# One first transfer, shorter small-operation runs, last probabilities scaled on GpSimd, and a second lowered head group in the second causal attention

## The chip, the cores and the metric

The kernel runs on the 8 cores of one Trainium2 chip. Each core takes 2 of the 16 batches, and no core waits for another. The metric is the device time in microseconds (us) of the slowest core. Engines are named as in the profile: PE (TensorE, matrix products; PEld is its weight load), DVE (VectorE), ACT (ScalarE), POOL (GpSimd), SP (the engine that only issues transfers here).

## What is computed

The input x is 16 batches of 128 tokens by 128 channels, the context 120 keys of 96 channels per batch. Six blocks add to a residual stream, each behind a layer norm:

```python
x = x + L0_attn(norm(x))                 # 16 heads of 8, causal, ALiBi slopes
x = x + L0_xattn(norm(x), ctx)           # 16 heads of 8 over 120 keys, then a 2-layer relu MLP
x = x + L0_ffn(norm(x))                  # top 2 of 16 experts on a hyperboloid, and a shared one
x = x + L1_attn(norm(x))                 # causal again, own layer norm, a gate per key
x = x + L1_xattn(norm(x), ctx)           # 16 heads of 64 over 120 keys ("the last attention")
x = x + L1_ffn(norm(x))                  # top 1 of 4 experts, gelu, final layer norm
```

The third block is the one with many small steps. With y the origin, and for each chosen expert's output o and weight w in turn, it makes `z = y + w*o; y = z / sqrt(-inner(z, z))`, where `inner` is minus the square of column 0 plus the squares of the others, and column 0 of every output is `sqrt(1 + sum of its squares)`.

## The kernel before, in words

A core keeps its two batches as two slots, 0 and 1, with separate buffers and four banks of PSUM (512 columns each) apiece. For each engine there is a table of named steps per slot, and a string of zeros and ones, `ORDER`, that says which slot's next step the engine takes. So each engine runs one fixed list of instructions, in which the two slots interleave; semaphores (`ev[...]`) let a step wait for a step of another engine, and whatever stands behind a waiting instruction waits as well.

Names used below, with the lines of the kernel before:

- **Start.** SP issues all loads in a row (lines 265 to 285), ACT two more (356, 357). `x_in` of slot 0 and of slot 1 are two transfers of 64 KB, the float32 identity and head masks a third (66 KB). `stats_of` (574 to 582) takes mean and variance of a slot, POOL raises the variance to the power -1/2 (314), `norm` (587) makes `xn`. PE turns it over (873), ACT copies it out, `project` (885 to 888) makes q, k and v; `k_heads` (603) spreads the keys over heads; `mask_scores` (910) and `slope_scores` (916) put mask and slopes into the banks; `scores` (931) adds the products.
- **Shift.** A softmax subtracts the largest score of each head. For a group of four heads (a bank) DVE takes the maximum (624) and writes the shifted scores (625). For the one group named by `LOWERED` it takes only the negated maximum (622), and ACT does the subtraction, a head at a time (396). PE turns the group over (941), ACT exponentiates (403), PE mixes values (957). "The first shift" is the first line 624 of slot 0.
- **Experts.** `outputs` (PE, 1074) makes the chosen experts' outputs, `shared_output` and `outputs` on DVE (725, 731) add parts of them; then three lengths are taken one after the other, DVE making the argument and POOL the power (318 and 323).

```python
                    link(square_of(1))
                    dve.tensor_scalar(sm[s][:, 12:15], sm[s][:, 6:9], 1.0, None, ALU.add).then_inc(ev["otime_in"][s], 1)
```

`length_one` (752 to 762), `length_two` (766 to 770), `length_three` (774 to 777) and `hyperbolic_end` (781) follow, then `stats_of(4)`.
- **Keeping PE busy.** `keep_warm` (879) multiplies zeros; some of it waits for a named step (`inner`: the argument of a length).
- **The last attention.** `peak` (DVE, 786) takes negated maxima, `wide_exps` (ACT, 431) exponentiates 16 heads one by one with their sums, `share` (DVE, 792 and 794) takes the inverse of the sums and multiplies 480 columns by it, PE turns the group over (948), DVE or ACT copies it out (799, 438), PE mixes (1127) and projects (1134).
- **The last block** is `choose` (806 to 812), `mask_x` (817), `expert_hidden` (1161), gelu (514) and the output (993).

## Time and profile before

| | |
|---|---|
| runs | 147.43 us median of 3 (146.75 to 147.52) |
| the profiled execution | 147.86 us |
| its span on the slowest core (core 6) | 146.1 us |
| spans of the eight cores | 142.7 to 146.1 us |
| busy on core 6 | PE 121.7, DVE 95.4, ACT 71.2, POOL 20.6 us |
| chain that ended last, by engine | PE 44%, ACT 21%, DVE 19%, issue 7%, transfers 4%, POOL 2% |

The span runs from a core's first instruction to its last; the time is 1.8 us longer. PE's busy time counts matmuls of zeros. In the page's second part each digit is a fortieth of the span (3.65 us on core 6); `PEclk` is the clock that the throttle granted to PE, 9 for full (2.4 GHz) and 5 for half (1.2 GHz). No engine is busy throughout: the two slots' chains of dependent steps decide, and with them the place where each engine's list puts a step.

### The profile page before, as it was taken

How to read it: one execution, taken by the hardware profiler on the slowest of the kernel's cores; microseconds unless marked ns; L12 is line 12 of the kernel's file. 1: busy time of each engine (PE TensorE's matmuls, PEld its weight loads, DVE VectorE, ACT ScalarE, POOL GpSimd, SP SyncE). 2: the span in 40 equal slices, each digit the busy share in tenths (PEclk: the TensorE clock that was granted, in tenths of full speed). 3: DMA queues.
4: the chain of work that ended last, by engine and by line, in shares of the span. 5: the costliest groups of instructions: out<-in, count | busy, mean ns of one | idle time of the engine just before them, and what ended most of it. 6: DMA issues, size and time to landing. Idle time of an engine off the chain costs nothing.

```text
span 146.1 us, 2813 instructions; the slowest of 8 cores (142.7 to 146.1 us)
## 1 busy us (share of the span) xinstructions
PE 121.7 (83%) x1063; PEld 89.6 (61%) x1068; DVE 95.4 (65%) x319; ACT 71.2 (49%) x218; POOL 20.6 (14%) x40
## 2 busy tenths in 40 slices
PE   6279789997989998999495988969979887997880
PEld 2043358874766797988272525446968685895860
DVE  2353996689924648938886889795379975432512
ACT  3021487427965698336003115458379998402010
POOL 2193000110001100002351330001010002020101
PEclk9968999999999999999959599999999999999998
DMA  4899999940000000000000000000000000000000
GB/s 110 177 272 220 424 304 298 302 123 7 0 0 0 4 0 0 4 0 0 0 2 0 0 4 0 0 0 0 4 0 2 0 7 0 0 4 0 7 11 18
DMA packets 3261, 8.43 MB, mean 58 GB/s; under 512 B 592, under 2 KB 2000, under 8 KB 2896
## 3 DMA queue, kind: packets, MB, share of 16 engines
q1 hardware_dynamic: 2960, 7.73, 18.3%
q10 hardware_dynamic: 288, 0.52, 1.6%
q8 instruction: 8, 0.13, 0.4%
q14 instruction: 5, 0.04, 0.1%
HBM read 7.73 MB, written 0.13 MB: 54 GB/s over the span
## 4 chain that ended last, share of the span: by engine, by line
PE 44%; ACT 21%; DVE 19%; issue 7%; DMA 4%; POOL 2%; POOLq 0%; SPq 0%; DVEq 0%; ACTq 0%
ACT big L431 6%; PE banks L1074 5%; DMA x_in<-x_dram 4%; PE banks L931 4%; DVE big L625 3%; PE banks L941 3%; DVE top L624 3%; PE banks L1134 3%; PE banks L1161 3%; PE banks L1093 3%; ACT big L403 2%; PE banks L1098 2%; PE banks L957 2%; PE banks L910 2%; PE banks L993 2%
## 5 line engine op out<-in xcount | busy, mean ns | idle before, releaser
L314 POOL TENSOR_TENSOR rstd<-variance,powers 128x1 f32<-128x1 f32 x14 | 7.8, 558 | 92.3 <-DVE variance L582 90.0
L403 ACT ACTIVATE big<-banks 128x512 f32<-128x512 f32 (+1 forms) x24 | 13.5, 603 | 4.4 <-PE banks L941 4.2
L941 PE MATMUL banks<-const,big 128*128 128x128 f32 (+1 forms) x96 | 13.7, 278 | 1.1 <-ACT big L396 0.7
L624 DVE TENSOR_REDUCE top<-banks 128x4 f32<-128x512 f32 (+1 forms) x18 | 12.1, 672 | 3.6 <-PE banks L931 3.6
L941 PEld LDWEIGHTS banks<-const,big 128*128 128x128 f32 (+1 forms) x96 | 10.4, 140 | 5.2 <-ACT big L396 2.2
L625 DVE TENSOR_TENSOR big<-banks,top 128x512 f32<-128x512 f32 (+1 forms) x18 | 12.2, 680 | 0.6
L431 ACT ACTIVATE big<-banks,top 128x120 f32<-128x120 f32 x32 | 11.4, 438 | 1.5 <-DVE top L786 1.5
L1074 PE MATMUL banks<-big,weights 128*128 128x256 f32 x32 | 9.3, 443 | 0.0
L879 PE MATMUL banks<-zeros 128*128 128x512 bf16 x24 | 7.3, 408 | 2.2 <-DVE small L753 1.3
L1161 PE MATMUL banks<-big,weights 128*128 128x128 f32 x64 | 8.3, 282 | 0.8 <-DVE big L817 0.8
L431 ACT ACTIVATION_READ_ACCUMULATOR big<-banks,top 128x1 f32 x32 | 8.9, 285 | 0.0
L1027 PEld LDWEIGHTS banks<-xT,weights 128*128 128x128 f32 x64 | 8.4, 191 | 0.3
L373 ACT ACTIVATE xT<-banks 128x128 f32<-128x128 f32 x10 | 2.8, 277 | 11.8 <-PE banks L873 11.8
L1027 PE MATMUL banks<-xT,weights 128*128 128x128 f32 x64 | 8.4, 275 | 0.0
L1161 PEld LDWEIGHTS banks<-big,weights 128*128 128x128 f32 x64 | 7.8, 192 | 1.0 <-DVE big L817 1.0
L873 PE MATMUL banks<-const,xn 128*128 128x128 f32 x12 | 3.7, 312 | 5.2 <-DVE xn L587 5.2
L957 PE MATMUL banks<-big,v_ones 128*32 128x128 f32 (+1 forms) x192 | 7.5, 278 | 0.3 <-ACT big L403 0.2
L1074 PEld LDWEIGHTS banks<-big,weights 128*128 128x128 f32 x32 | 6.9, 225 | 1.3 <-issue 0.2
L396 ACT ACTIVATE big<-banks,top 128x128 f32<-128x128 f32 (+1 forms) x24 | 6.8, 372 | 1.0 <-DVE top L622 1.0
L931 PE MATMUL banks<-k_by_head,q_heads 32*128 32x512 f32 (+1 forms) x48 | 6.5, 612 | 0.7 <-ACT q_heads L380 0.7
L910 PE MATMUL banks<-const 128*128 128x512 bf16 x16 | 5.9, 460 | 1.3 <-ACT v_ones L387 0.6
L879 PEld LDWEIGHTS banks<-zeros 128*128 128x128 bf16 x29 | 2.9, 108 | 6.3 <-issue 2.1
(219 smaller groups left out, 272.2 us busy)
## 6 DMA issues: line engine op xcount, KB each, us to landing
weights<-weights_dram SPq DMA_DIRECT2D x1, 1801.0 KB, 13.4
weights<-weights_dram SPq DMA_DIRECT2D x1, 1410.0 KB, 22.3
weights<-weights_dram SPq DMA_DIRECT2D x2, 512.0 KB, 17.0
weights<-weights_dram SPq DMA_DIRECT2D x1, 768.0 KB, 10.5
const<-c_dram SPq DMA_DIRECT2D x1, 512.0 KB, 15.5
weights<-weights_dram SPq DMA_DIRECT2D x1, 449.5 KB, 8.0
row_parts<-dense_part_ SPq DMA_DIRECT2D x3, 128.2 KB, 20.6
weights<-weights_dram SPq DMA_DIRECT2D x1, 259.0 KB, 15.7
```

Source lines behind the costliest of these rows:

```text
L403: act.activation(probs[s][0:keys, 4 * T * g:4 * T * g + 4 * T], b[s][g][0:keys, :], ACT.Exp, scale=scale)\
L431: ins = act.activation(probs[s][:, C * h:C * h + C], b[s][g][:, at:at + C], ACT.Exp, bias=top[s][:, h:h + 1], accum_out=rsum[s][:, h:h + 1])
L624: link(dve.tensor_reduce(largest, sc, AX.X, ALU.max))
L625: dve.tensor_tensor(shifted[s][:, 4 * keys * g:4 * keys * g + 4 * keys].rearrange("p (j t) -> p j t", j=4), sc, largest.unsqueeze(2).to_br ...
L879: pe.matmul(b[s][0], zeros[:, 0:128], zeros[:, :], start=True, stop=True)
L910: pe.matmul(b[s][g].rearrange("p (j t) -> p j t", j=4), k16("ident"), k16("causal").unsqueeze(1).to_broadcast([128, 4, T]), start=True, st ...
L931: pe.matmul(b[s][g][:, 0:4 * keys], qq[s][rows_, :], kx[s][rows_, 0:4 * keys], start=(a == 1), stop=True).then_inc(ev[f"scores{a}"][s], 1)
L941: last = pe.transpose(b[s][g][0:keys, T * j:T * j + T], shifted[s][:, at:at + keys], ident)
L957: last = pe.matmul(b[s][2 * half][VW * j:VW * j + VW, 0:T], vv[s][0:keys, VW * h - VW // 2 * r:VW * h - VW // 2 * r + VW], probs[s][0:keys ...
L1027: last = pe.matmul(b[s][k][:, 128 * c:128 * c + 128], w(2, name)[:, at:at + 128], xT[s][:, :], start=False, stop=(c == 3))
L1074: pe.matmul(to.rearrange("p (j t) -> p j t", j=2), w(2, "w2")[:, 128 * c:128 * c + 128], chunks[:, :, c, :], start=(c == 0), stop=False)
L1161: pe.matmul(to, w(5, "w1")[:, FI * e + 128 * c:FI * e + 128 * c + 128], fT[s][:, T * e:T * e + T], start=(e == 0), stop=False)
```

## The change

Four things are changed, and the order strings with them.

1. x of both slots, the float32 identity and the head masks lie in one array `first` and come in one transfer; the weights of the first block are issued by SP behind it and no longer by ACT, and so are the rows of biases (sixth). The context of both slots is one transfer.
2. The small operations of the three lengths are fewer: the columns for time are 1 through the biases, so that the sums of squares hold the "+ 1" (line 734 is gone); terms of the weights alone are made earlier (`weight_terms`, now 761 to 764); the products of two outputs leave column 0 out and write to a buffer `crossed` of their own; `length_one` goes from nine instructions to seven, `length_two` from four to three.
3. In the last attention DVE takes only the inverse (`invert`, 806), and POOL multiplies (`share`, 334).
4. `LOWERED` names two groups for the second causal attention, 1 and 2.

The masks of banks 3 and 2 (`mask_last`, `mask_third`) are steps of their own in PE's list, each with its own waits. The core of the diff:

```diff
-LOWERED = 1
+LOWERED = {0: (1,), 1: (1,), 2: (1, 2)}
+FIRST = [("x0", D), ("x1", D), ("ident", 128), ("head", 4)]
-            load(0, x_loaded, x_in, x)
-            load(1, x_loaded, x_in, x)
-            load_const(0, K32, c32, "ident", "head", fcol)
-            load_const(1, K16, c16, "ident", "slope_k", ccol)
+            sp.dma_start(first[:, :], x).then_inc(first_loaded, 16)
+            sp.dma_start(W[0][:, :], wts[0]).then_inc(w_loaded[0], 16)
+            load_const(0, K16, c16, "ident", "slope_k", ccol)
             sp.dma_start(W[1][:, :], wts[1]).then_inc(w_loaded[1], 16)
-            for n in range(SLOTS):
-                load(n, ctx_loaded, ctx_in, ctx)
+            sp.dma_start(ctx_both[:, :], ctx).then_inc(ctx_loaded, 16)
+            sp.dma_start(raw[:, :], rows).then_inc(rows_loaded, 16)
...
+                def share(g):
+                    pool.wait_ge(ev["inverse3"][s], nth(n, "inverse3", g))
+                    heads = probs[s][:, 4 * C * g:4 * C * g + 4 * C].rearrange("p (c t) -> p c t", c=4)
+                    inv = inverse[s][:, 4 * g:4 * g + 4]
+                    pool.tensor_tensor(heads, heads, inv.unsqueeze(2).to_broadcast([128, 4, C]), ALU.mult)\
+                        .then_inc(ev["share3"][s], 1)
...
-            act.dma_start(W[0][:, :], wts[0]).then_inc(w_loaded[0], 16)
-            act.dma_start(raw[:, :], rows).then_inc(rows_loaded, 16)
...
-                    link(square_of(1))
-                    dve.tensor_scalar(sm[s][:, 12:15], sm[s][:, 6:9], 1.0, None, ALU.add).then_inc(ev["otime_in"][s], 1)
-                    for at, i, j, to in ((36, 0, 1, junk), (37, 0, 2, z), (38, 1, 2, yy)):
+                    square_of(1).then_inc(ev["otime_in"][s], 1)
+                    for k, (i, j) in enumerate(((0, 1), (0, 2), (1, 2))):
...
+                def weight_terms():
+                    dve.tensor_scalar(w1_twice, w1, 2.0, None, ALU.mult)
+                    dve.tensor_scalar(w2_twice, w2, 2.0, None, ALU.mult)
+                    dve.tensor_scalar(one_w1w1, w1, w1, 1.0, ALU.mult, ALU.add)
+                    link(dve.tensor_scalar(one_w2w2, w2, w2, 1.0, ALU.mult, ALU.add))
                 def length_one():
                     dve.wait_ge(ev["otime"][s], nth(n, "otime"))
-                    link(dve.tensor_scalar(sm[s][:, 45:46], t1, 2.0, w1, ALU.mult, ALU.add))
-                    dve.tensor_scalar(sm[s][:, 28:29], sm[s][:, 45:46], w1, 1.0, ALU.mult, ALU.add)\
+                    dve.tensor_scalar(sm[s][:, 34:35], t1, w1_twice, one_w1w1, ALU.mult, ALU.add)\
                         .then_inc(ev["inner"][s], 1)
-                    link(dve.tensor_scalar(p12, t1, t2, sm[s][:, 36:37], ALU.mult, ALU.subtract))
-                    link(dve.tensor_scalar(c2, p12, w1, t2, ALU.mult, ALU.add))
-                    dve.tensor_scalar(c2, c2, w2_twice, 0.0, ALU.mult, ALU.max)
-                    link(dve.scalar_tensor_tensor(sm[s][:, 40:42], sm[s][:, 9:11], t3, sm[s][:, 37:39],
+                    dve.tensor_scalar(p23, t2, t3, sm[s][:, 38:39], ALU.mult, ALU.subtract)
+                    link(dve.scalar_tensor_tensor(sm[s][:, 39:41], sm[s][:, 10:12], t1, sm[s][:, 36:38],
                                                   ALU.mult, ALU.subtract))
...
-                def share(g):
-                    dve.wait_ge(ev["probs3"][s], nth(n, "probs3", g))
-                    inv = inverse[s][:, 4 * g:4 * g + 4]
-                    link(dve.reciprocal(inv, rsum[s][:, 4 * g:4 * g + 4]))
-                    heads = probs[s][:, 4 * C * g:4 * C * g + 4 * C].rearrange("p (c t) -> p c t", c=4)
-                    dve.tensor_tensor(heads, heads, inv.unsqueeze(2).to_broadcast([128, 4, C]), ALU.mult)\
-                        .then_inc(ev["share3"][s], 1)
+                def invert(g):
+                    dve.wait_ge(ev["probs3"][s], nth(n, "probs3", g))
+                    dve.reciprocal(inverse[s][:, 4 * g:4 * g + 4], rsum[s][:, 4 * g:4 * g + 4])\
+                        .then_inc(ev["inverse3"][s], 1)
...
-    "pool": "01010100000101111101001101",
+    "pool": "0101010000010111110100001111001101",
```

What stands in the lists, at the three places that matter most. First PE, the first attention; before (the digit behind a name is the slot):

```order
L873 MATMUL banks0<-const32,xn0 128x128
L879 MATMUL banks0<-zeros 128x512
L873 MATMUL banks1<-const32,xn1 128x128
L885 MATMUL banks0<-xT0,weights0 128x128
L886 MATMUL banks0<-xT0,weights0 128x128
L888 MATMUL banks0<-weights0,xT0 128x128
L910 MATMUL banks0<-const16 128x512 x4
L916 MATMUL banks0<-const16 128x512 x4
L931 MATMUL banks0<-k_by_head0,q_heads0 128x512 x4
L885 MATMUL banks1<-xT1,weights0 128x128
```

and now:

```order
L885 MATMUL banks0<-first,xn0 128x128
L891 MATMUL banks0<-zeros 128x512
L897 MATMUL banks0<-xT0,weights0 128x128
L898 MATMUL banks0<-xT0,weights0 128x128
L900 MATMUL banks0<-weights0,xT0 128x128
L922 MATMUL banks0<-const16 128x512 x4
L937 MATMUL banks0<-const16 128x512 x4
L950 MATMUL banks0<-k_by_head0,q_heads0 128x512 x4
L885 MATMUL banks1<-first,xn1 128x128
L897 MATMUL banks1<-xT1,weights0 128x128
```

Slot 1's turning over (873, now 885) moved from ahead of slot 0's projection to behind slot 0's scores. Second PE in the expert block, where slot 1's outputs are made; before:

```order
L1084 MATMUL banks0<-const32,big0 128x128 x2
L1074 MATMUL banks1<-big1,weights2 128x256 x4
L879 MATMUL banks0<-zeros 128x512 x4
L1066 MATMUL banks1<-const32,extra1 128x128
L1074 MATMUL banks1<-big1,weights2 128x256 x4
L1078 MATMUL banks1<-masksT1,row_parts 128x128 x2
L879 MATMUL banks0<-zeros 128x512 x2
```

and now:

```order
L1104 MATMUL banks0<-first,big0 128x128 x2
L1094 MATMUL banks1<-big1,weights2 128x256 x4
L1086 MATMUL banks1<-first,extra1 128x128
L891 MATMUL banks0<-zeros 128x512 x3
L1094 MATMUL banks1<-big1,weights2 128x256 x4
L1098 MATMUL banks1<-masksT1,row_parts 128x128 x2
L1104 MATMUL banks1<-first,big1 128x128 x2
```

The four matmuls of zeros (three of them wait for slot 0's first length, one for its second) became three that wait for the first, and slot 1's sums (1066, now 1086) are turned over ahead of them. Third DVE, from slot 1's first length on; before:

```order
L762 COPY big1<-small1 128x3
L603 SCALAR_TENSOR_TENSOR k_by_head0<-banks0,weights3,const32 128x512
L766 SCALAR_TENSOR_TENSOR small1<-small1 128x1
L768 SCALAR_TENSOR_TENSOR small1<-small1 128x1
L769 TENSOR_SCALAR small1<-small1 128x1
L770 SCALAR_TENSOR_TENSOR z1<-big1,small1,const32 128x128
L611 TENSOR_SCALAR gate0<-gate0 128x1
```

and now:

```order
L777 COPY big1<-small1 128x3
L781 SCALAR_TENSOR_TENSOR small1<-small1 128x1
L783 SCALAR_TENSOR_TENSOR small1<-small1 128x1
L784 SCALAR_TENSOR_TENSOR z1<-big1,small1,const32 128x128
L614 SCALAR_TENSOR_TENSOR k_by_head0<-banks0,weights3,first 128x512
L622 TENSOR_SCALAR gate0<-gate0 128x1
```

Slot 1's second length moved ahead of slot 0's keys. A little further on, slot 1's `xn` (587, now 598) moved from behind the first shift of slot 0 to ahead of it. On POOL the eight multiplications of the last attention stand in one row, with slot 0's power for the last block behind them.

## Rows read from the trace of the kernel before

**Rows 1.** Cores; span of a core and its mean granted clock.

```profile
core 3: 143.1 us, clock 1.000
...
core 6: 146.1 us, clock 0.961
```

**Rows 2.** Page of core 3, then of core 6: granted clock in tenths, 40 slices.

```profile
PEclk9999999999999999999999999999999999999999
...
PEclk9968999999999999999959599999999999999998
```

**Rows 3.** Timeline of core 6, VectorE, one GpSimd: start, us, instruction [idle before].

```profile
3.88 0.29 DVE L574 BATCH_NORM_STATS2 stats<-x_in 128x6 f32<-128x128 f32 x1 [1.75 <-DMA x_in<-x_dram]
...
6.56 0.29 DVE L574 BATCH_NORM_STATS2 stats<-x_in 128x6 f32<-128x128 f32 x1 [1.98 <-DMA x_in<-x_dram]
...
7.17 0.34 DVE L587 TENSOR_SCALAR xn<-x_in,mean_var,rstd 128x128 f32<-128x128 f32 x1
7.96 0.61 DVE L587 TENSOR_SCALAR xn<-x_in,mean_var,rstd 128x128 f32<-128x128 f32 x1 [0.45 <-POOL rstd L314]
...
13.36 0.69 DVE L624 TENSOR_REDUCE top<-banks 128x4 f32<-128x512 f32 x1 [2.16 <-PE banks L931]
...
7.88 0.61 POOL L347 CAST dense_part_<-raw_rows 128x513 bf16<-128x513 f32 x1
```

**Rows 4.** Timeline of core 4, VectorE, then TensorE, up to the first shift.

```profile
4.41 0.29 DVE L574 BATCH_NORM_STATS2 stats<-x_in 128x6 f32<-128x128 f32 x1 [2.29 <-DMA x_in<-x_dram]
...
5.85 0.35 DVE L587 TENSOR_SCALAR xn<-x_in,mean_var,rstd 128x128 f32<-128x128 f32 x1
...
11.59 0.69 DVE L624 TENSOR_REDUCE top<-banks 128x4 f32<-128x512 f32 x1 [1.91 <-PE banks L931]
...
6.34 0.45 PE L873 MATMUL banks<-const,xn 128*128 128x128 f32 x1 [1.86 <-DVE xn L587]
```

**Rows 5.** Timeline: core 3 (two VectorE rows), then core 6 (TensorE, VectorE).

```profile
11.84 0.69 DVE L624 TENSOR_REDUCE top<-banks 128x4 f32<-128x512 f32 x1 [1.91 <-PE banks L931]
...
74.99 0.35 DVE L725 SCALAR_TENSOR_TENSOR big<-weights,small,banks 128x128 f32<-128x128 f32 x1
...
73.38 3.53 PE L1074 MATMUL banks<-big,weights 128*128 128x256 f32 x8
...
78.00 0.35 DVE L725 SCALAR_TENSOR_TENSOR big<-weights,small,banks 128x128 f32<-128x128 f32 x1 [1.47 <-ACT extra L482]
```

**Rows 6.** Timeline of core 6, VectorE, lengths of slot 1.

```profile
79.85 0.17 DVE L734 TENSOR_SCALAR small<-small 128x3 f32<-128x3 f32 x1
...
82.94 0.75 DVE L603 SCALAR_TENSOR_TENSOR k_by_head<-banks,weights,const 128x512 f32<-128x512 f32 x1
83.61 0.21 DVE L766 SCALAR_TENSOR_TENSOR small<-small 128x1 f32<-128x1 f32 x1
```

**Rows 7.** Core 6: line 396; then 88 to 98, busy PE, PEld, DVE, ACT, POOL.

```profile
L396 ACT ACTIVATE big<-banks,top x24: 353/370/397, 15.4 to 97.3; 128x128 f32<-128x128 f32 x16, 128x120 f32<-128x120 f32 x8
...
88.00:98.00 10.00, 8.05 (x76) 4.56 (x74) 8.75 (x18) 5.81 (x18) 0.00 (x0) 1.00 0.00 0
```

**Rows 8.** Timeline of core 6, last attention, ScalarE, then VectorE, then GpSimd.

```profile
106.71 0.36 ACT L431 ACTIVATE big<-banks,top 128x120 f32<-128x120 f32 x1 [1.47 <-DVE top L786]
...
115.94 1.20 ACT L438 ACTIVATE big<-banks 120x512 f32<-120x512 f32 x2
...
108.22 0.18 DVE L792 RECIPROCAL inverse<-rsum 128x4 f32<-128x4 f32 x1 [0.69 <-ACT big L431]
...
122.04 0.66 DVE L794 TENSOR_TENSOR big<-big,inverse 128x480 f32<-128x480 f32 x1
...
122.00 0.55 POOL L314 TENSOR_TENSOR rstd<-variance,powers 128x1 f32<-128x1 f32 x1 [15.42 <-DVE variance L582]
```

**Rows 9.** Groups of GpSimd of core 6: busy us, mean ns, idle before.

```profile
L350 POOL TENSOR_TENSOR raw_rows<-raw_rows,dense_part_ 128x513 f32<-128x513 f32 x2 | 2.3, 1158 | 0.2
...
L329 POOL TENSOR_TENSOR y_state<-weights,res 128x128 f32<-128x128 f32 x2 | 0.9, 454 | 1.0 <-DVE xn L587 1.0
```

180 lines of the change are left out of this document (101 added, 79 removed).

## The prediction

> **What bounds the kernel now.** I read the cores first. Core 3 has the full clock throughout and spans 143.1 us; core 6 spans 146.1 and its clock averages 0.961 [rows 1]. The page then says where the clock falls: on core 6 near 8 to 12 us and again near 73 to 84; core 3 has no such place [rows 2]. Third, the timelines of the start, on core 6 [rows 3] and on core 4 [rows 4], whose x came earlier. The mark that I follow is the first shift (line 624, slot 0): 11.84 on core 3, 13.36 on core 6 [rows 3, 5]. From it to the end of the span core 3 takes 143.1 - 11.84 = 131.3, core 6 146.1 - 13.36 = 132.7. The 1.5 between these arises before line 725 of the experts: 74.99 - 11.84 = 63.15 on core 3, 78.00 - 13.36 = 64.64 on core 6 [rows 5], and after it the two are equal (68.1 each). So a late start is passed on one to one, and one fall of the clock, in the middle, costs 1.5. The slowest core has both. The early fall costs nothing that I can find: core 6's own start, from its second line 587 (7.96) to the shift (13.36), takes 5.40, core 4's, with one x less to wait for, 5.74 from 5.85 to 11.59 [rows 3, 4].
>
> The sum goes by the profiled execution, 147.86 (the span and 1.76 around it), which lies 0.43 above the median of the runs, 147.43.
>
> **Part A, the first transfer.** On core 6 DVE waits for x twice: the first arrives before 3.88, the second only before 6.56, 2.7 later; slot 0's `norm` comes last, at 7.96 [rows 3]. On core 4 the line 574 shown comes at 4.41 and is enough for `norm` at 5.85 [rows 4]. Now one transfer of about 194 KB brings both x, identity and masks, and has the queue to itself until the next is issued. It can't beat the 3.9 of one x by much, and should not be later than 6.5, when the second of two transfers and parts of a third were in. I take 4.1 for the slowest core, near the earlier row, since the transfer goes over the same engines with nothing ahead of it. From landing to the first shift core 4 takes 11.59 - 4.41 = 7.2 [rows 4]; the new list of PE turns over one slot, not two, ahead of slot 0's projection, which takes off about 0.2 (half of one 0.45 [rows 4]). So 4.1 + 7.0 = 11.1 against 13.36: a gain of 2.25. If it lands at 3.3 it is 3.0; at 6.5 it is nothing.
>
> What is behind it in SP's queue: W[0] is next, needed by the projection some 2.6 after landing; the 16-bit constants are third, needed by the mask matmuls some 4 after. Both loads were in flight at the same time as x before, and what stood second then was in by 6.56 [rows 3], so I cost them at nothing; the cover is gone if W[0] comes after 6.7.
>
> Against that stands the new order. Slot 1's turning over is behind slot 0's scores, so slot 1's first attention begins later and its last shift lies behind slot 0's steps. One maximum is 0.69 [rows 3] and the pair 1.4 at most. The cost is between nothing and that pair; I take 0.6, since slot 1's last shift is one of eight and DVE has idle time before its first (2.16 [rows 3]). Part A: 2.25 - 0.6 = 1.65.
>
> The unhindered 587 takes 0.34, the one that runs beside POOL's cast at 7.88 takes 0.61 [rows 3], so POOL's work can slow DVE's and the other way round. The Trainium skill ("SBUF — State Buffer", Who interferes with whom) says why: the two share a port pair under an exclusive lock, a `tensor_scalar` in its two-port mode contends for it, while an instruction of DVE with one input at most in SBUF and outside that mode does not. The rows agree in the first half. For part D the rule would leave the sum as it is, since beside the shares DVE reads banks of PSUM.
>
> **Part B, the clock in the middle.** PE's matmuls of slot 1's outputs take 3.53 for eight at half clock [rows 5]; they come behind a stretch in which PE waits for slot 0's small operations and fills it with zeros that themselves wait. In the new list the last zeros and the outputs wait only for slot 0's first length, not for its second: the longest of the waits is shorter by one round of POOL and DVE. Whether the clock then holds is open. Core 3 has the same program and no fall [rows 2], so it is near the edge. If no core falls the gain is 63.15 to 64.64, 1.5; I take 1.45. If one falls it is zero. I give it somewhat better than even.
>
> **Part C, lengths and second causal attention.** Gone from slot 1's chain are line 734, 0.17, and one small operation ahead of the first length, about 0.21 as its neighbours, and slot 0's keys, 0.75, no longer stand between slot 1's first and second lengths [rows 6]: up to 1.1. But slot 0's first shift now waits behind slot 1's `xn`. `weight_terms` (four operations, 0.2 each) are made while the outputs are still on PE. `crossed` only removes a wait. The lowering takes a subtraction of 0.69 or so off DVE per slot, which is busy 8.75 of 10 us in that stretch, and puts four activations of 0.37 on ACT, busy 5.81 of 10 [rows 7]: eight in all, 3.0. Ends: a gain of 1.1 + 0.7 = 1.8, with all of it on the path, or a loss of 3.0 less the 0.7 of DVE, 2.3. I take nothing: ACT has 4.2 idle there, but a lowered group's four activations are a chain of 1.5 where DVE wrote the group in about 0.7, and flips and exponentials stand behind it. That is the value nearest to the middle, with no row closer.
>
> **Part D, the last attention.** ACT sets the pace: from 106.71 to 115.94 it finishes six groups of four heads, 1.54 each [rows 8]. DVE's inverse and multiplication, 0.18 + 0.66, lie beside it. On POOL a multiplication of 128 elements takes 0.454, of 513 1.158 [rows 9], so for 480 I estimate 0.454 + 352 x 0.704 / 385 = 1.10. That is less than the 1.54, so POOL keeps up. It could be as low as 0.61 (the cast [rows 3]) and as high as twice 1.10, since the inverse is read spread over 120 columns, of which no row tells. The last multiplication ended on DVE at 122.70, and it had stood behind slot 0's norm; on POOL the last sums are there 0.5 to 1.0 before, and it ends near 122.1. Slot 0's power for the last block ran at 122.00 [rows 8] and now stands behind it: 0.2 later, passed on to the router. One cancels the other, and ACT's next exponentials depend on neither: zero. The Trainium skill ("GPSIMD Engine Reference", the measured numbers of `tensor_tensor`) has about 2.6 cycles per element at 1.2 GHz, an estimate of 1.04 for 480; the sum would be the same.
>
> **Sum.** 147.86 - 1.65 - 1.45 = 144.8; by the median of the runs 144.3. I forecast 144.5, with 52%.
>
> **Rivals.**
> (a) The clock still falls on some core, in the middle. For it: six fortieths of core 6's page are disturbed and the start of the fall has little to do with the instructions removed. Against it: the shorter wait. Time 144.5 + 1.45 = 146.0. 24%.
> (b) The second lowered group sits on the path: ACT, not DVE, decides between 88 and 98. For it: 3.0 of new activations, in two blocks of 1.5. Against: DVE is the busier, 8.75 to 5.81 [rows 7]. Time 144.5 + 2.3 = 146.8. 10%.
> (c) All is a little better: the new order costs nothing in the first attention (0.6) and the subtraction off DVE shows once (0.7). Time 143.2. 7%.
> (d) POOL is slow in the shares, and it is slower than before. The eight stand in a row, the first can start at 108.22 + 0.18 = 108.4, the last ended at 122.70 [rows 8]: they decide from (122.70 - 108.4) / 8 = 1.79 each, and outweigh all gains from (14.3 + 3.1) / 8 = 2.17. At 2.5, past twice my estimate, 20.0 - 14.3 = 5.7 is added: 150.2. Against it: 1.158 for 513 elements with two full operands [rows 9]. 4%.
> That the one transfer is no earlier than the two were (landing at 6.5, gain of A gone) gives 144.5 + 2.25 = 146.75. 3%.
>
> **How the numbers follow.** The measurement tells a change of 0.5% from none, 0.7 us: faster is under 146.7, slower over 148.2. The forecast and (c) are faster throughout, (a) in nine of ten, (b) in half, the late transfer in half: about 0.83. Within: a tenth of (a), parts of (b) and of the late transfer, 0.10. Slower: (d), the far end of (b) and of the order's cost, 0.07. Most of the chance is on one side. The range is 142.6, which is (c) with x at 3.5, to 147.0, (a) with half of (b)'s price or (b) itself; left out are (d), the far end of (b), and a gain over 4.8.
>
> **What would show it.** A: line 585 starts once, near 4.1 on the slowest core, and the first line 635 near 11.1; if it is past 12.5 A is wrong. Slot 1's last shift in the first attention shows the 0.6. B: PEclk of all cores at 9 between 70 and 80 us; one with 5s is (a). Span less first shift near 130.4 on the slowest core. C: ACT's line 406 in the second causal attention, and whether DVE idles there for ACT or PE, which would be (b). D: the mean of line 334 near 1.10; above 1.8 is (d); PE waiting for POOL at line 961 or 968 says that the shares are late. The prediction is wrong as a whole if the slowest core is within 0.5% of before with the first shift at 11.1: then the order cost what the transfer gave.

## The result, and the profile after

The changed kernel takes 145.33 us, median of 20 runs (144.16 to 155.91); the kernel before, run beside it, 147.41 (20 runs). The ratio of the two is 0.9833, with a 95% interval of 0.9809 to 0.9857: about 2.5 us faster. In some executions the cores of one die run at a lower clock and take some per cent longer; these are left out of every ratio, though not of the medians. The forecast of 144.5 stood 2.9 below the 147.4.

The cores first, as in [rows 1]: span and mean granted clock of three of the eight.

```profile
core 0: 142.7 us, clock 0.975
...
core 4: 140.6 us, clock 1.000
...
core 5: 146.0 us, clock 0.948
```

And the granted clock of the same three, in fortieths of the span, as in [rows 2].

```profile
PEclk9999999999999999999985699999999999999999
...
PEclk9999999999999999999999999999999999999999
...
PEclk9955599999999999999999999999999999998697
```

Core 4 is undisturbed: 140.6, against 142.7 on core 4 before. Core 0 has its fall in the three slices from 71 to 82 us (3.57 each). Core 5 fell at the start and again at the end. The execution in the profile took 147.99, because of core 5, which is left out of the readings below except where it is named. Spans of the other cores are 140.6 to 142.7, those of before 142.7 to 146.1.

The same marks in both traces show where time went. All are starts of VectorE's instructions on core 4, which pays for no fall of the clock behind the first shift in either profile (the one that its page shows before, at 75 to 82 us, leaves the stretch there at the 24.6 of core 3). Behind the first shift the stretches repeat on the other cores where the clock doesn't fall, to 0.06, the last of them to 0.17.

| stretch on core 4 (line before, line after) | before | after | difference |
|---|---|---|---|
| x landed (574, 585) to the first shift (624, 635) | 7.18 | 6.29 | -0.89 |
| to the eighth line 624 / 635 | 19.47 | 19.36 | -0.11 |
| to slot 0's shared output (725, 735) | 35.20 | 34.94 | -0.26 |
| to slot 1's shared output | 8.45 | 7.80 | -0.65 |
| to slot 1's second length (766, 781) | 5.62 | 4.09 | -1.53 |
| to the first inverse of the last attention (792, 806) | 24.60 | 25.31 | +0.71 |
| to slot 0's router (806, 818) | 16.15 | 16.52 | +0.37 |
| to slot 1's router | 8.45 | 8.45 | 0 |
| to slot 1's masked product (817, 829) | 2.16 | 2.59 | +0.43 |
| to the end | 11.06 | 11.06 | 0 |

The first row is not a gain of the new list alone: on core 4 the pair of matmuls that opens the projection (line 885, now 897) took 0.69 before and 0.46 after, and what that means is the subject of the start below. The 0.26 ahead of slot 0's shared output is not explained by any run.

From the first shift to the end it is 131.16 and 130.12. Three rows of the middle, before; the first column is the start in us:

```profile
66.26 0.35 DVE L725 SCALAR_TENSOR_TENSOR big<-weights,small,banks 128x128 f32<-128x128 f32 x1 [0.49 <-ACT extra L482]
...
80.33 0.21 DVE L766 SCALAR_TENSOR_TENSOR small<-small 128x1 f32<-128x1 f32 x1
...
104.93 0.18 DVE L792 RECIPROCAL inverse<-rsum 128x4 f32<-128x4 f32 x1 [0.69 <-ACT big L431]
```

and after:

```profile
64.75 0.35 DVE L735 SCALAR_TENSOR_TENSOR big<-weights,small,banks 128x128 f32<-128x128 f32 x1 [1.09 <-ACT extra L492]
...
76.64 0.22 DVE L781 SCALAR_TENSOR_TENSOR small<-small 128x1 f32<-128x1 f32 x1
...
101.95 0.18 DVE L806 RECIPROCAL inverse<-rsum 128x4 f32<-128x4 f32 x1 [0.98 <-ACT big L441]
```

From the first to the last of them it is 38.67 before and 37.20 after: 1.47 less, in the stretch for which the forecast had nothing. Inside it the second length comes much earlier (80.33 - 66.26 = 14.07, then 76.64 - 64.75 = 11.89), and a third of that (0.71) is given back before the last attention.

The start, VectorE's landing and first shift, then TensorE's projection and mask matmuls. Core 4 after:

```profile
4.16 0.29 DVE L585 BATCH_NORM_STATS2 stats<-first 128x6 f32<-128x128 f32 x1 [2.00 <-DMA first<-x_dram]
...
10.45 0.69 DVE L635 TENSOR_REDUCE top<-banks 128x4 f32<-128x512 f32 x1 [1.62 <-PE banks L950]
...
6.86 0.46 PE L897 MATMUL banks<-xT,weights 128*128 128x128 f32 x2 [0.24 <-ACT xT L383]
...
7.60 0.59 PE L922 MATMUL banks<-const 128*128 128x512 bf16 x2
```

and core 3 after, where x landed 0.84 earlier:

```profile
3.32 0.29 DVE L585 BATCH_NORM_STATS2 stats<-first 128x6 f32<-128x128 f32 x1 [1.16 <-DMA first<-x_dram]
...
11.41 0.69 DVE L635 TENSOR_REDUCE top<-banks 128x4 f32<-128x512 f32 x1 [2.57 <-PE banks L950]
...
6.16 0.77 PE L897 MATMUL banks<-xT,weights 128*128 128x128 f32 x2
...
7.57 2.11 PE L922 MATMUL banks<-const 128*128 128x512 bf16 x4
```

Of the two, core 3 has x first and shifts last. Its two matmuls of line 897 take 0.77 and not 0.46, its four of line 922 take 2.11 where core 4 needs 0.59 for two. So TensorE runs at about half pace there, although the granted clock of this stretch reads 1.00 on both cores. The 0.84 of the early landing are lost, and 0.96 more.

The fall in the middle, TensorE on core 0, whose clock fell (projection, zeros, the next masks):

```profile
74.94 0.77 PE L897 MATMUL banks<-xT,weights 128*128 128x128 f32 x2 [0.70 <-ACT xT L380]
...
77.32 4.58 PE L891 MATMUL banks<-zeros 128*128 128x512 bf16 x12
...
81.73 0.59 PE L922 MATMUL banks<-const 128*128 128x512 bf16 x2
```

and on core 4, whose clock did not:

```profile
74.58 0.46 PE L897 MATMUL banks<-xT,weights 128*128 128x128 f32 x2 [0.70 <-ACT xT L380]
...
79.11 0.59 PE L922 MATMUL banks<-const 128*128 128x512 bf16 x2
```

The projection takes 0.77 for 0.46, and then twelve matmuls of zeros take 4.58, ahead of the masks at 81.73. From the projection to these masks core 0 needs 6.79, core 4 4.53. Slot 1's outputs, where the fall hit before [rows 5], now run at full pace on every core. The zeros ahead of them on core 6 before:

```profile
73.00 0.39 PE L879 MATMUL banks<-zeros 128*128 128x512 bf16 x1 [0.81 <-DVE small L766]
```

and the outputs on core 0 after:

```profile
69.17 1.89 PE L1094 MATMUL banks<-big,weights 128*128 128x256 f32 x8
```

The eight matmuls take 1.89 for the 3.53 of core 6. The pause of 0.81 for slot 0's second length is gone; the one for its first length is still there (0.95 on core 0). From slot 0's shared output to slot 1's, five of the eight cores needed 9.76 to 9.96 before, three 8.45; now all need 7.80.

The multiplications on GpSimd, the group of core 4 (busy us, mean ns, idle before):

```profile
L334 POOL TENSOR_TENSOR big<-big,inverse 128x480 f32<-128x480 f32 x8 | 7.9, 986 | 8.5 <-DVE inverse L806 8.5
```

They take 0.986 each, where the estimate was 1.10, and VectorE's took 0.66 [rows 8].

### The profile page after: what moved, and what is told of

It reads as the page before. It is cut to its first block, busy times and chain, and to the rows that moved or that the text cites. A ratio compares the mean times of both kernels' runs of the same rounds, so it can differ in the third digit from the quotient of the medians.

```text
span 146.0 us, 2823 instructions; the slowest of 8 cores (140.6 to 146.0 us)
## 1 busy us (share of the span) xinstructions
PE 124.1 (85%) x1068; PEld 90.8 (62%) x1068; DVE 87.6 (60%) x307; ACT 73.5 (50%) x226; POOL 28.8 (20%) x48
## 4 chain that ended last, share of the span: by engine, by line
PE 47%; ACT 24%; DVE 12%; issue 9%; POOL 4%; DMA 2%; POOLq 0%; DVEq 0%
ACT big L441 8%; PE banks L961 5%; PE banks L950 4%; PE banks L1094 4%; ACT big L413 4%; PE banks L1113 3%; ACT big L406 3%; PE banks L1181 3%; PE banks L1118 2%; DMA first<-x_dram 2%; PE banks L977 2%; PE banks L922 2%; ACT L464 2%; POOL rstd L316 2%; PE banks L1147 1%
## 5 line engine op out<-in xcount | busy, mean ns | idle before, releaser
L961 PE MATMUL banks<-first,big 128*128 128x128 f32 (+1 forms) x96 | 13.9, 284 | 0.7 <-ACT big L406 0.7
L961 PEld LDWEIGHTS banks<-first,big 128*128 128x128 f32 (+1 forms) x96 | 10.9, 144 | 4.9 <-ACT big L406 2.6
L635 DVE TENSOR_REDUCE top<-banks 128x4 f32<-128x512 f32 (+1 forms) x16 | 10.8, 672 | 4.5 <-PE banks L950 4.5
L636 DVE TENSOR_TENSOR big<-banks,top 128x512 f32<-128x512 f32 (+1 forms) x16 | 10.9, 679 | 0.6
L1181 PE MATMUL banks<-big,weights 128*128 128x128 f32 x64 | 9.9, 318 | 1.2 <-DVE big L829 1.2
L334 POOL TENSOR_TENSOR big<-big,inverse 128x480 f32<-128x480 f32 x8 | 7.9, 986 | 8.5 <-DVE inverse L806 8.5
L406 ACT ACTIVATE big<-banks,top 128x128 f32<-128x128 f32 (+1 forms) x32 | 9.2, 386 | 0.1
L950 PE MATMUL banks<-k_by_head,q_heads 32*128 32x512 f32 (+1 forms) x48 | 7.9, 734 | 0.1
L1094 PE MATMUL banks<-big,weights 128*128 128x256 f32 x32 | 7.6, 383 | 0.0
L320 POOL TENSOR_TENSOR small<-small,powers 128x3 f32<-128x3 f32 x4 | 3.4, 857 | 21.0 <-DVE small L725 16.7
```

What stands on the lines that cost most here:

```text
L406: ins = act.activation(shifted[s][:, keys * h:keys * h + keys], b[s][g][:, at:at + keys], ACT.Identity, bias=top[s][:, h:h + 1])
L635: link(dve.tensor_reduce(largest, sc, AX.X, ALU.max))
L636: dve.tensor_tensor(shifted[s][:, 4 * keys * g:4 * keys * g + 4 * keys].rearrange("p (j t) -> p j t", j=4), sc, largest.unsqueeze(2).to_br ...
L950: pe.matmul(b[s][g][:, 0:4 * keys], qq[s][rows_, :], kx[s][rows_, 0:4 * keys], start=(a == 1), stop=True).then_inc(ev[f"scores{a}"][s], 1)
L961: last = pe.transpose(b[s][g][0:keys, T * j:T * j + T], shifted[s][:, at:at + keys], ident)
L1094: pe.matmul(to.rearrange("p (j t) -> p j t", j=2), w(2, "w2")[:, 128 * c:128 * c + 128], chunks[:, :, c, :], start=(c == 0), stop=False)
```

## The experiments

All of them start from the changed kernel. Where a ratio is given it is to the kernel before, timed beside it; the changed kernel's is 0.9833. In the middle of the program the stretches of the table repeat so well (0.06) that one profiled execution can tell a difference of some tenths.

**The first transfer.** `old_start` goes back to three transfers and to ScalarE's two loads:

```diff
-            sp.dma_start(first[:, :], x).then_inc(first_loaded, 16)
-            sp.dma_start(W[0][:, :], wts[0]).then_inc(w_loaded[0], 16)
+            for name in ("x0", "x1"):
+                sp.dma_start(first[:, acol[name]], x[:, acol[name]]).then_inc(x_loaded[int(name[1])], 16)
+            consts = slice(acol["ident"].start, acol["head"].stop)
+            sp.dma_start(first[:, consts], x[:, consts]).then_inc(ident_loaded, 16)
...
+            act.dma_start(W[0][:, :], wts[0]).then_inc(w_loaded[0], 16)
+            act.dma_start(raw[:, :], rows).then_inc(rows_loaded, 16)
```

> The changed kernel with the transfers of before at the start: x of slot 0, x of slot 1, identity and head masks in three transfers by SP, the first block's weights and the rows of biases by ScalarE. All orders stay. The prediction's part A: the first shift on the slowest core moves from about 11.9 back to 13.4 and the time grows by 1.5 to 2.2 us. Rival: the first matmuls run at half pace when x is early (on cores with x at 3.3 the four mask matmuls take 2.0 us, on core 4 with x at 4.2 they take 1.2), so an early x is paid back and the time grows by under 0.8 us.

146.47 us, ratio 0.9945 (0.9914 to 0.9975). The difference to the changed kernel's ratio is 0.0112, or 1.65 us, with about 0.6 either way by the two intervals. The first shifts lie at 11.47 to 13.53 us, three of them past 13.4, where the changed kernel had 10.45 to 11.91; from there on only falls of the clock differ. All orders stay those of the changed kernel (and the context stays one transfer), so this is what the other transfers gave. It has the size that part A was put at, though its two halves were not as forecast: see below.

**The pause ahead of the first projection.** `start_zeros`:

```diff
-KEEP_WARM = {'start': (7, 8), ...
+KEEP_WARM = {'start': (10, 8), ...
```

> The changed kernel with 10 matmuls of zeros at the start instead of 7, so that TensorE is busy to about 5.9 us and not to 4.5. From x's landing to the first shift the changed kernel takes 6.29 us on cores where the first projection runs at full pace (0.46 for two matmuls) and 7.3 to 8.1 on those where it runs at half (0.77). Theory: the pause between the zeros and the first turning over keeps the pace at half; with 10 more cores take 6.3, and the time falls by 0.5. Rival: the pace is set by something else, the zeros only stand in the way where x is early (up to 0.6 later), and the time is the same or 0.5 more.

143.72 us, ratio 0.9750 (0.9686 to 0.9813, which just overlaps the interval of the changed kernel). From the landing to the first shift: 6.29, 6.44, 6.28, 6.28, 6.29, 6.29, 6.35 and 6.57 us on the eight cores, where the changed kernel has 7.42, 7.35, 7.61, 8.09, 6.29, 7.79, 7.59 and 7.98. Core 7 had x at 3.04, the earliest of all, TensorE ahead, VectorE behind:

```profile
6.01 0.46 PE L897 MATMUL banks<-xT,weights 128*128 128x128 f32 x2 [0.24 <-ACT xT L383]
...
3.04 0.29 DVE L585 BATCH_NORM_STATS2 stats<-first 128x6 f32<-128x128 f32 x1 [0.88 <-DMA first<-x_dram]
...
9.61 0.69 DVE L635 TENSOR_REDUCE top<-banks 128x4 f32<-128x512 f32 x1 [1.62 <-PE banks L950]
```

The pair of line 897 takes 0.46, which is full pace, and nothing is lost but the 0.28 by which the zeros stood in the way. The pair takes 0.46 on all eight cores here; with seven zeros it takes 0.77 on six and 0.46 on two, cores 4 and 5. The theory holds in its result. It holds over the other profiles too: in the eight with seven zeros and the one transfer the landing is 6.29 to 6.30 from the first shift on 20 of 64 cores and 7.15 to 8.55 on the rest; in the four with ten zeros it is 6.29 to 6.75 on all 32.

Why it holds is less clear. With ten zeros TensorE was busy to 5.4 to 5.8 us; with seven it was idle from 4.5 until `xn` was ready at 5.25 (core 3) or 6.10 (core 4). That core 4 ran at full pace after the longer of these pauses shows that the pause alone does not say on which side a core falls. More zeros also mean longer work ahead of the pause, and no run separates the two. The Trainium skill ("TensorE: Matmul & The Clock Gate", Part 1) says of the start that it differs from run to run how many matmuls run at the lower of the two levels, 1.2 and 2.4 GHz. Six cores against two, in one execution of one program, agree.

**The zeros beside the lengths.** `few_zeros`:

```diff
-KEEP_WARM = {... 'step0': (3, 5), 'step1': (1, 5), 'step2': (1, 2), ...
+KEEP_WARM = {... 'step0': (3, 2), 'step1': (1, 2), 'step2': (1, 1), ...
```

> The changed kernel with 5 matmuls of zeros instead of 12 beside slot 1's three lengths. In the profile of the changed kernel a fall of the clock at 75 us costs 0.2 to 0.5 on four cores and 1.8 on core 0, where the zeros run at half pace (0.45 each instead of 0.24) ahead of slot 0's masks and scores. Theory: the zeros are what costs 1.8; with 5 a fall costs at most 0.5 (second length of slot 1 to first inverse 25.3 to 25.8 on every core). Rival: fewer zeros leave TensorE thinner there, more cores fall, or longer, and the time is 0.5 us or more above the changed kernel's.

143.78 us, ratio 0.9750 (0.9695 to 0.9806), 0.0083 or 1.2 us below the changed kernel's. Five of the eight cores have a fall at 75 us, among them core 0. TensorE on core 0:

```profile
75.64 0.75 PE L897 MATMUL banks<-xT,weights 128*128 128x128 f32 x2 [0.70 <-ACT xT L380]
...
78.01 1.56 PE L891 MATMUL banks<-zeros 128*128 128x512 bf16 x4
...
79.95 0.59 PE L922 MATMUL banks<-const 128*128 128x512 bf16 x2
```

The projection runs at half pace (0.75), but the zeros are out of the way in 1.56 and the masks start on time: from the second length of slot 1 to the first inverse it is 25.28 to 25.33 on all eight cores. A fall there costs nothing any more. In the changed kernel the same stretch is 25.3 (cores 1, 4 and 5), 25.5 to 25.8 (2, 3, 6, 7) and 27.10 (core 0). It is the zeros that were on the path, and not the slower work in front of them.

**One lowered group.** `one_lowered`:

```diff
-LOWERED = {0: (1,), 1: (1,), 2: (1, 2)}
+LOWERED = {0: (1,), 1: (1,), 2: (1,)}
```

With it the second lowering, one step for each slot, is taken out of ScalarE's list.

> The changed kernel with only group 1 lowered in the second causal attention; the step of the second lowering is taken out of ScalarE's list, all else stays. From slot 1's second length (line 781) to the first inverse of the last attention the changed kernel takes 32.91 us on core 4, before the change 33.97. The prediction put the lowering at nothing, with ends at a gain of 0.7 and a loss of 2.3. Theory: VectorE, busy 8.75 of 10 us there before, is the bound, and the second lowering gave the 1.1: without it the stretch takes 34 and the time is 1.0 to 1.4 us more (ratio 0.991). Rival: the new order gave it, and the time stays within 0.4.

145.67 us, ratio 0.9842 (0.9778 to 0.9906), no difference that the timing can tell. The stretch to the first inverse is 25.83 to 25.85 on the five cores without a fall, for 25.3: the second lowered group gives 0.53. The theory had said 1.1 for the stretch and at least 1.0 for the time; of the rival, the time held (within 0.4) and the claim that the order gave it all did not. Two subtractions of 0.69 were taken off VectorE, and 0.53 of these 1.38 shows.

**The small operations.** `old_lengths` puts four back for each slot:

```diff
-                    square_of(1).then_inc(ev["otime_in"][s], 1)
+                    link(square_of(1))
+                    dve.tensor_scalar(spare[s][:, 0:3], sm[s][:, 6:9], 0.0, None, ALU.add).then_inc(ev["otime_in"][s], 1)
...
+                    link(dve.tensor_scalar(spare[s][:, 3:4], t1, 2.0, w1, ALU.mult, ALU.add))
                     dve.tensor_scalar(sm[s][:, 34:35], t1, w1_twice, one_w1w1, ALU.mult, ALU.add)\
...
+                    dve.tensor_scalar(spare[s][:, 4:5], t2, 2.0, w1, ALU.mult, ALU.add)
...
-                    dve.scalar_tensor_tensor(half_sum, r1, c3, q23, ALU.mult, ALU.add)
+                    link(dve.scalar_tensor_tensor(half_sum, r1, c3, q23, ALU.mult, ALU.add))
+                    dve.tensor_scalar(spare[s][:, 5:6], t2, 2.0, 0.0, ALU.mult, ALU.max)
```

> The changed kernel with the small operations that the change took out put back in kind and number: a copy of the three sums behind the second square (0.17), one operation ahead of the first length's argument, one more behind it, one more behind the second argument. All orders stay. Between slot 0's line 735 and slot 1's second length (line 781) the changed kernel takes 7.79 + 4.10 = 11.89 us, the one before 14.07 on cores without a fall of the clock. Theory: the small operations give about 0.4 of these 2.2 for each slot on the way, so the stretch takes 12.7 with them. Rival: they lay beside GpSimd's powers and TensorE's outputs, and the new order gave nearly all; the stretch grows by under 0.3.

The three parts of the stretch are 8.00, 4.67 and 25.46 for 7.80, 4.09 and 25.31 of the changed kernel: 0.20 + 0.58 + 0.15 = 0.93 in all, on all eight cores. The expectation had said 0.8 to the second length, it is 0.78; the forecast had counted 0.38 (0.17 and 0.21) for the whole. In this one execution (144.11 us) no core's clock fell at all: the granted clock is 1.000 on all eight, and the time is no longer than that of the changed kernel, whose path is shorter. Whether fewer small operations bring on falls of the clock is open: this is a single execution.

**The order of keys and second length.** `keys_first` exchanges one pair in VectorE's list; after the edit slot 0's keys come first:

```
L614 SCALAR_TENSOR_TENSOR k_by_head0<-banks0,weights3,first 128x512
L781 SCALAR_TENSOR_TENSOR small1<-small1 128x1
```

> The changed kernel with one edit in VectorE's list: slot 0's keys (line 614, 0.75 us) ahead of slot 1's second length (line 781), as before. Theory: the second length comes 0.6 to 0.75 later, but what counts is the first inverse of the last attention; from slot 0's line 735 to it the changed kernel takes 37.2 us (7.79 + 4.10 + 25.3), before the change 38.7. If slot 1's chain of lengths sets the end of that stretch it takes 37.8 to 37.9 now; rival: slot 0's keys set it, and earlier keys make it shorter, 36.9 or less.

On the six cores without a fall the second length comes 0.67 later (4.77 for 4.09), the first inverse that much less behind it (24.63 for 25.31). The sum of the two is 29.40 both times. So the stretch's end does not ask which of the two is first, and a large part of the 1.53 in the table was only moved. Neither expectation had this.

Added up, the lowering and the small operations (0.53 and 0.93) make 1.46, next to the 1.47 of the table. That is a sum of two runs and not a run of both, and it fits as a total only. Of the 0.65 between the two shared outputs `old_lengths` returns 0.20. The rest was given by something that no run takes back, most likely TensorE's new order ahead of slot 1's outputs, and as much is lost again further on: that part of the order, like this pair, gave nothing that lasts.

**The multiplication on VectorE again.** `share_dve`:

```diff
-                    pool.tensor_tensor(heads, heads, inv.unsqueeze(2).to_broadcast([128, 4, C]), ALU.mult)\
-                        .then_inc(ev["share3"][s], 1)
...
-                    dve.reciprocal(inverse[s][:, 4 * g:4 * g + 4], rsum[s][:, 4 * g:4 * g + 4])\
...
+                    link(dve.reciprocal(inv, rsum[s][:, 4 * g:4 * g + 4]))
...
+                    dve.tensor_tensor(heads, heads, inv.unsqueeze(2).to_broadcast([128, 4, C]), ALU.mult)\
                         .then_inc(ev["inverse3"][s], 1)
```

> The changed kernel with the multiplication of the last probabilities back on VectorE, right behind the inverse; GpSimd has nothing to do there. From ScalarE's first activation of the last attention to slot 0's router the changed kernel takes 18.03 us on core 4, before the change 17.66. Theory as in the prediction: ScalarE sets the pace and where the multiplication runs is worth nothing, within 0.3 us either way. Rival: GpSimd's 0.99 against VectorE's 0.66 is on the path once at the end of each slot, and the way back is 0.3 to 0.7 faster. Second rival: VectorE, with 8 times 0.66 more, falls behind in this order and the time grows by over 1 us.

Ratio 0.9930 (0.9876 to 0.9984), 1.4 us more than the changed kernel's; the median of all twelve runs is 148.36 us. From the first inverse to slot 0's router it is 18.6 on the six cores without a fall in that stretch, for 16.5: 2.1 more. The second rival holds. In this list of VectorE there is no room for 0.66 more eight times; in the list of before there was, with 16.15 for the stretch.

**Only the last group on VectorE.** `last_on_dve` starts from the three edits below:

```diff
                 def share(g):
+                    if g == 3:
+                        return
...
                 def invert(g):
...
+                    if g < 3:
+                        dve.reciprocal(inv, rsum[s][:, 4 * g:4 * g + 4]).then_inc(ev["inverse3"][s], 1)
+                        return
+                    link(dve.reciprocal(inv, rsum[s][:, 4 * g:4 * g + 4]))
...
+                    dve.tensor_tensor(heads, heads, inv.unsqueeze(2).to_broadcast([128, 4, C]), ALU.mult)\
```

> The kernel with the three edits, and for the last of the four groups of each slot VectorE takes the inverse and multiplies too (0.66), GpSimd keeps three of four. Theory: GpSimd's 0.99 is on the path only where nothing of ScalarE is left to cover it, behind the last group; from the first inverse to slot 0's router 16.50 becomes 16.15, as before the change, and the time falls by 0.3. Rival: the loss of 0.37 in this stretch comes from the order of TensorE's turns and not from GpSimd; the stretch stays at 16.5 or grows by the 0.66 that VectorE has more.

144.56 us, ratio 0.9818 (0.9792 to 0.9844), where its base has 0.9692. The stretch is 17.95 for 16.5 on five cores. TensorE, the mixes that wait for VectorE's copies, in the changed kernel on core 4:

```profile
107.94 1.09 PE L1147 MATMUL banks<-big,lv 120*64 120x128 f32 x16 [0.92 <-DVE big L811]
...
115.39 1.10 PE L1147 MATMUL banks<-big,lv 120*64 120x128 f32 x16 [0.63 <-DVE big L811]
```

and here on core 1:

```profile
108.37 1.09 PE L1153 MATMUL banks<-big,lv 120*64 120x128 f32 x16 [1.65 <-DVE big L816]
...
116.54 1.09 PE L1153 MATMUL banks<-big,lv 120*64 120x128 f32 x16 [1.35 <-DVE big L816]
```

The idle time in front of them, for VectorE's copy of a turned group, grows from 0.92 to 1.65 and from 0.63 to 1.35. The multiplication of 0.66 stands in VectorE's list ahead of that copy (line 811, now 816). The theory of this run is refuted: in this list the way back costs 1.45, so it can't show whether GpSimd is part of the 0.37.

**The masked product.** `mask_first`, one pair exchanged in VectorE's list; after the edit slot 1's product comes first:

```
L829 TENSOR_TENSOR big1<-banks1,xT1 128x512
L656 SCALAR_TENSOR_TENSOR z0<-banks0,xn0 128x128
```

> The changed kernel with one edit: on VectorE slot 1's masked product (line 829) stands ahead of slot 0's last residual (line 656) again, as it did before. In the changed kernel line 829 starts 2.59 us after the last block's router (line 818) of slot 1 on every core, before the change 2.16. Theory: the residual in front costs these 0.43, so the distance goes back to 2.16 and the time falls by 0.4, the ratio to the kernel before from 0.983 to 0.980. Rival: the 0.43 comes from TensorE's list, which is not touched; distance 2.59 and no change in time.

144.40 us, ratio 0.9786 (0.9729 to 0.9843). The distance is 2.17 on every core, and the span less the first shift 129.6 to 129.7 on the six without a fall at 75 us, for 130.12 on core 4 of the changed kernel. But `share_dve`, `one_lowered` and `old_lengths` had 2.24 with the residual still in front of the product, and for the residual nothing but the 0.07 between 2.17 and 2.24 is then left. Hence `two_memsets`:

```diff
             links = [0] * SLOTS
+            for s in range(SLOTS):
+                dve.memset(pad[s][:, :], 0.0)
```

> The changed kernel with two more small memsets on VectorE at the start, where it waits for x anyway. From slot 1's router (line 818) to its masked product (829) the changed kernel takes 2.59 us on every core, but 2.24 with the multiplications on VectorE, with one lowered group and with the old lengths, all of which only change how many instructions VectorE had before. Theory: of the 0.43, 0.35 hang on the place of this instruction in VectorE's stream; with two more ahead the distance is 2.24. Rival: it is what runs beside it, and it stays 2.59.

2.24 on all eight cores. VectorE of the changed kernel on core 4:

```profile
126.92 0.16 DVE L818 TENSOR_REDUCE small<-banks 128x1 f32<-128x4 f32 x1 [2.84 <-PE banks L1161]
...
128.24 0.29 DVE L656 SCALAR_TENSOR_TENSOR z<-banks,xn 128x128 f32<-128x128 f32 x1 [0.24 <-PE banks L1015]
...
129.51 0.69 DVE L829 TENSOR_TENSOR big<-banks,xT 128x512 f32<-128x512 f32 x1 [0.98 <-PE banks L1171]
```

and with the two memsets, core 1:

```profile
127.03 0.16 DVE L820 TENSOR_REDUCE small<-banks 128x1 f32<-128x4 f32 x1 [2.84 <-PE banks L1163]
...
128.34 0.29 DVE L658 SCALAR_TENSOR_TENSOR z<-banks,xn 128x128 f32<-128x128 f32 x1 [0.24 <-PE banks L1017]
...
129.26 0.69 DVE L831 TENSOR_TENSOR big<-banks,xT 128x512 f32<-128x512 f32 x1 [0.63 <-PE banks L1173]
```

The residual starts 1.32 and 1.31 behind the router in both; the product starts 1.27 behind it in the one, 0.92 in the other, with the same TensorE instruction named as the releaser. So 0.35 of the 0.43 hang on the place in VectorE's stream, and 0.07 go with the exchange of the residual. The pause is not gone: with the memsets the stretch between the two slots' shared outputs is 8.16 for 7.80, 0.36 more, and from the first shift to the end core 1 still needs 130.08.

**Three edits together**, and then the pauses at 75 us. `three_edits` is `mask_first`, `start_zeros` and `few_zeros` in one:

> The changed kernel with three edits that were seen apart: slot 1's masked product ahead of slot 0's residual on VectorE, 10 matmuls of zeros at the start instead of 7, and 5 beside slot 1's lengths instead of 12. Theory: they lie in three different stretches and add up: 0.42 at the end, 0.9 to 1.2 before the first shift (landing to first shift 6.29 us on nearly every core), and no core pays more than 0.1 for a fall at 75 us. From the first shift to the end 129.6 on every core, slowest span near 140.0, time near 141.8, ratio to the kernel before 0.966 to 0.972. Rival: the three share what they gave, since the slowest core of eight was set by one of them at a time, and the ratio stays at the 0.975 that two of them had alone.

142.84 us, ratio 0.9692 (0.9663 to 0.9721). From the first shift to the end it is 129.6 to 129.7 on every core, and the spans are 139.5 to 140.1. The edits add up in the stretches, as the theory had it, and the ratio lies in the middle of what it expected. The time of 141.8 was put too low: the profiled execution itself took 142.12, 2.0 above its slowest span.

`more_x4` on top of it:

```diff
-KEEP_WARM = {... 'x4': (1, 3), ...
+KEEP_WARM = {... 'x4': (3, 3), ...
```

> The kernel with the three edits, and 3 matmuls of zeros instead of 1 beside slot 0's norm ahead of the second causal attention, where TensorE pauses 0.39, 0.61 and 0.70 us in a row. Theory: these pauses come before every fall at 75 us; with the zeros no core falls there. Since 5 zeros already make a fall cost nothing, the time is the same (within 0.3) and the clock tells the two apart. Rival: the clock still falls on two to five cores.

142.34 us, ratio 0.9677 (0.9647 to 0.9707). Core 0, granted clock and TensorE around slot 0's turning over (line 882):

```profile
PEclk9999999999999999999999999999999999999998
...
72.45 0.82 PE L888 MATMUL banks<-zeros 128*128 128x512 bf16 x3 [0.38 <-DVE variance L588]
...
73.45 0.33 PE L882 MATMUL banks<-first,xn 128*128 128x128 f32 x1 [0.18 <-DVE xn L595]
...
74.48 0.46 PE L894 MATMUL banks<-xT,weights 128*128 128x128 f32 x2 [0.70 <-ACT xT L377]
```

and core 4 of `three_edits`:

```profile
PEclk9999999999999999999996899999999999999998
...
72.36 0.39 PE L888 MATMUL banks<-zeros 128*128 128x512 bf16 x1 [0.39 <-DVE variance L588]
...
73.37 0.33 PE L882 MATMUL banks<-first,xn 128*128 128x128 f32 x1 [0.62 <-DVE xn L595]
...
74.40 0.77 PE L894 MATMUL banks<-xT,weights 128*128 128x128 f32 x2 [0.70 <-ACT xT L377]
```

With three zeros the idle time ahead of line 882 is 0.18, with one 0.62, and the projection behind (line 894) takes 0.46 and 0.77. No core falls at 75 us with the first, four do with the second. All executions say the same: a mean granted clock under 0.990, which in these two profiles only the cores with a fall at 75 us have, stands at 4 of 32 cores with three zeros and at 29 of 40 with one. So the theory of the pauses holds nearly always, and not on every core. As expected the time hardly differs: the two intervals overlap. This is the fastest version run, 3.2% below the kernel before.

## Why the prediction was right, and where it was not

The direction and the size held: 2.9 us were forecast, 2.5 measured. The steps were less good than that, and part of the agreement is chance.

- **Part A, landing.** Forecast 4.1 on the slowest core, measured 3.27 to 4.16. Right.
- **Part A, landing to first shift.** "So 4.1 + 7.0 = 11.1": the term of 7.0 was mis-sized. It is 6.29 at full pace and 7.35 to 8.09 at half, and the latest first shift was 11.91, or 11.73 without core 5. I had taken 7.18 of core 4 [rows 4] for a property of the list, and the 0.45 of its turning over showed half pace already: later in the same trace the same matmul takes 0.27 to 0.33. The gain on the latest core, 13.55 to 11.91, is 1.64 where 2.25 was said.
- **Part A, the order's 0.6.** The delay came, and more than was said. The last shift of the first attention (the sixth line 624, now 635) on core 4, before and after:

```profile
20.00 0.68 DVE L624 TENSOR_REDUCE top<-banks 128x4 f32<-128x512 f32 x1
```

```profile
19.93 0.68 DVE L635 TENSOR_REDUCE top<-banks 128x4 f32<-128x512 f32 x1
```

It is 8.41 behind the first shift before and 9.48 after, 1.07 later. But it cost nothing: two shifts on, at the eighth line 635, the way is 0.11 shorter. The two errors cancel, and the 1.65 of part A is what `old_start` gave back. That the sum was right is chance.
- **Part B.** "I take 1.45" was for no fall at all. Rival (a) came in its mechanism: five of eight cores fell in the profile. The outputs themselves are spared on all eight cores, as part B hoped, and the shorter wait that it named is there (0.81 less); but the fall moved behind them, to slot 0's projection at 75 us, which has pauses of 0.39, 0.62 and 0.70 in front. `more_x4` shows that filling these takes most of the falls away. The fall costs 0.2 to 0.5 there on four cores and 1.8 on one. The price of the rival (1.45 again) missed what stands behind the fall: twelve zeros.
- **"The early fall costs nothing that I can find."** This failed. I had compared core 6 with core 4 up to the first shift, and both ran their first projection at about half pace, as every core of the kernel before did (0.63 to 0.77 for the pair of line 885). `few_zeros` shows the price: its cores 0 and 2 have a fall from 7 us on behind a projection at full pace and need 7.41 and 7.50 from landing to first shift, core 3 without it 6.29. That is 1.1 to 1.2. A longer one costs more: on core 5 of the changed kernel it lasted to 18 us and the first shift to the eighth line 635 took 21.68 for 19.36, 2.3 more, and a further fall at the end cost 1.7 (12.72 for 11.06 behind the masked product). That is one core of one execution.
- **Part C.** "I take nothing": mis-sized by 1.47. The small operations gave 0.93 and not 0.38: I counted two of slot 1's chain, where four for each slot are gone and slot 0's stand in the same list of VectorE. The lowering gave 0.53 and not 0, and the 0.75 for slot 0's keys was worth nothing. Here "VectorE busy 8.75 of 10 us" [rows 7] was the sign to follow; the chain of four activations, which I set against it, did not outweigh it.
- **Part D.** The estimate for the multiplication, 1.10, was near (0.986), and rival (d) had no case. But slot 0's router came later: 16.52 behind the first inverse for 16.15. Put at zero, it is a loss of 0.37. VectorE on core 4 before:

```profile
117.60 0.29 DVE L645 SCALAR_TENSOR_TENSOR res<-banks,res 128x128 f32<-128x128 f32 x1 [0.26 <-PE banks L1137]
...
121.08 0.16 DVE L806 TENSOR_REDUCE small<-banks 128x1 f32<-128x4 f32 x1 [1.41 <-PE banks L1141]
```

and after, with GpSimd's power for slot 0's norm:

```profile
114.59 0.66 DVE L811 COPY big<-banks 120x512 f32<-120x512 f32 x1
115.16 0.28 DVE L656 SCALAR_TENSOR_TENSOR res<-banks,res 128x128 f32<-128x128 f32 x1
...
118.47 0.16 DVE L818 TENSOR_REDUCE small<-banks 128x1 f32<-128x4 f32 x1 [1.28 <-PE banks L1161]
...
116.26 0.55 POOL L316 TENSOR_TENSOR rstd<-variance,powers 128x1 f32<-128x1 f32 x1 [0.53 <-DVE variance L593]
```

The forecast had the power wait for the multiplications. It did not: GpSimd was idle for 0.53 in front of it, waiting for VectorE, and its last multiplication ended 13.79 behind the first inverse where VectorE's had ended 14.48 behind it. What is late is slot 0's residual (line 645, now 656), 13.21 for 12.67. TensorE has its sums ready at 114.76, and the residual starts 0.40 behind that, where it took 0.03 before, because a copy of slot 1 (line 811) now stands ahead of it in VectorE's list. So this trace puts most of the loss on the new order of VectorE and not on GpSimd's 0.99 for 0.66; no run exchanges the two steps, so it is read and not shown. Of the contention that the prediction weighed, nothing was seen here: GpSimd's eight multiplications took 0.985 to 0.989 each on every core.
- **Not in the prediction at all:** slot 1's masked product, 0.43 late. The exchange of lines 656 and 829 was there to be read in the order and I read the start, the experts and the keys only; the 0.35 of it that hang on the place in VectorE's stream could not be read there.

The whole: 1.65 at the start (from `old_start`) and 1.04 from the first shift on (131.16 - 130.12) make 2.69, against 2.46 measured (0.0167 of 147.4). The forecast had 1.65 and 1.45 for it. So nothing is left for part B on the slowest core, as far as sums with 0.6 of noise can say. `few_zeros` agrees: with the price of the falls at 75 us taken away the time is 1.2 lower, so the slowest of eight cores did still pay about as much as before. What the forecast got from part B came instead from part C, less what part D and the masked product lost.

## What to carry to other kernels

Matmuls of zeros that keep TensorE's clock up have a price when they fail: at half clock twelve of them took 4.58 us and stood in front of the real work. Put them where the engine would pause anyway (three more at the start, two more beside a norm), and few where real work waits behind them. When a clock differs from core to core, compare the same stretch between two marks on all cores; stretches without a fall repeat here to 0.06 us, and parts of a change can then be told apart by one edit each. On an engine that runs two slots from one list, count an operation that is taken out in both slots' chains, since each waits behind the other's.
